# Self-attention of a cross-attention and expert block in 64-row tiles for pairs of heads, causal masks as matmuls with an identity

## What was changed

Self-attention takes the form of cross-attention: q and k are split into two fp32r parts, 32 rows of products and 3 for the maximum lie in a 64-row tile, and two heads (r = 0, 1) share the array. A slot of the maxima now holds one block of queries for two heads, up to 512 keys each, so the first half of the rows has 8 slots a unit instead of 16 of one head each, the second half 16 as before; one DVE reduce reads both heads. The masks stay matmuls of a 128-row bf16 identity and come behind both matmuls of a pair, with no `tile_position`. The rows of the maxima go in by one copy on ACT and one on DVE a unit (before: three and one), through `pair_rows`, which cross-attention uses already. The constant rows are set by GpSimd and not by DMA, and the steps of `way` for the second half take turns in the two slots of the maxima. Exponentials and values stay as they are.

```diff
+def slots2(half):
+
+    return [(qb, t, c) for qb in range(QB) for t in range(PAIRS) for c in range(half + 1)]
+
+
+def width2(half, qb, c):
+
+    return ((qb + 1) * P, True) if c == half else (QH, False)
...
-        side += [("max", u, t) for t in range(HG * QB)]
+        side += [("max", u, x) for x in slots2(u // NG)]
         if u:
 
-            side.insert(len(side) - HG * QB + AHEAD, ("rows", u - 1, 0))
+            side.insert(len(side) - len(slots2(u // NG)) + AHEAD, ("rows", u - 1, 0))
     side.append(("rows", UNITS - 1, 0))
     main = [(w, u, x) for u in range(UNITS) for kt in range(kts2(u // NG) + 1)
-            for w, x in ([("score", (kt, h)) for h in range(HG)] if kt < kts2(u // NG) else [])
+            for w, x in ([("score", (kt, t)) for t in range(PAIRS)] if kt < kts2(u // NG) else [])
...
-    way = [(0, 1800), (2500, 2000), (6000, 3500), (10500, 3500), (15500, 700), (18000, 1400), (20500, 1300),
-           (23000, 1900)]
+    way = [(0, 1800), (2500, 2000), (6000, 3500), (10500, 3500), (15500, 700), (18000, 1500), (20500, 2100)]
...
-                columns = (half * QB + x % QB + 1) * P
-                now = start + pe(columns + P)
-                dve = max(dve, now + HANDOVER) + vector(columns)
-                if x == HG * QB - 1:
-                    ready["parts", u] = dve + 1000
+                w0, diagonal = width2(half, x[0], x[2])
+                now = start + 60 + pe(w0) + 600 * diagonal
+                dve = max(dve, now + HANDOVER) + vector(2 * w0)
+                if x == slots2(half)[-1]:
+                    ready["parts", u] = dve + 1500
...
-                now = start + pe(columns + P * (x[0] >= half * QB))
-                act = max(act, now + HANDOVER) + scalar(columns)
-                scores = scores[1:] + [act + HANDOVER]
+                now = max(start, scores[1]) + 60 + pe(columns) + 600 * (x[0] >= half * QB)
+                for _ in range(2):
+                    act = max(act, now + HANDOVER) + scalar(columns)
+                    scores = scores[1:] + [act + HANDOVER]
...
-        k2parts = nc.dram_tensor("k2parts", [PARTS, P, N], BF16, kind="Internal").ap()
-        q2parts = nc.dram_tensor("q2parts", [PARTS, P, N], BF16, kind="Internal").ap()
+        k2parts = nc.dram_tensor("k2parts", [SPLIT, P, N], F32, kind="Internal").ap()
+        q2parts = nc.dram_tensor("q2parts", [SPLIT, P, N], F32, kind="Internal").ap()
...
+        Q20, K20, Q21, _, K21 = shared(("Q20", [P, H // 2, QH], F32R), ("K20", [P, H // 2, QH], F32R),
+                                       ("Q21", [P, H // 2, QH], F32R), ("between", [P, B1 - 3 * H * QH], BF16),
+                                       ("K21", [P, H // 2, QH], F32R))
+        q2s, k2s = (Q20, Q21), (K20, K21)
...
-                    for j in range(PARTS):
-                        for i in range(PARTS):
-                            r = (PARTS * j + i) * HD
-                            put(dst[half][r:r + HD, :, :], src[j if k else i], S[t + f"_in{half}"])
+                    for j in range(SPLIT):
+                        for i in range(SPLIT):
+                            src = parts[j if k else i, :, n].rearrange("(t r d) n -> r d t n", r=2, d=HD)
+                            for r in range(2):
+                                row = 64 * r + (SPLIT * j + i) * HD
+                                put(dst[half][row:row + HD, :, :].bitcast(F32), src[r], S[t + f"_in{half}"])
...
+            def fixed_rows(dst, value):
+                for r in range(2):
+                    for t in range(0, H // 2, 2):
+                        pool.memset(dst[64 * r + TERMS:64 * r + 64, t:t + 2, :].bitcast(F32), value)\
+                            .then_inc(S["fixed2"], 1)
+
+            pool.wait_ge(S["av_done"], APU * (UNITS - 2))
+            fixed_rows(Q20, 0.0)
+            fixed_rows(K20, 1.0)
+            for t in ("q2stored", "k2stored"):
+                pool.wait_ge(S[t], 16)
+            fixed_rows(Q21, 0.0)
+            pool.wait_ge(S["av_done"], APU * UNITS)
+            fixed_rows(K21, 1.0)
...
-                    kt, h = x
+                    kt, t = x
                     a = ABASE2[u] + kt
-                    if h == 0:
+                    if t == 0:
                         act.wait_ge(S["av_done"], a - STEP + 1)
                     c0 = cols2(half, kt)
-                    n = SBASE2[u] + HG * kt + h
-                    exp_tile(n, PR[:, a % STEP, h, c0:QH], ps[:, score_bank(n), c0:QH])
+                    for h in (2 * t, 2 * t + 1):
+                        n = SBASE2[u] + HG * kt + h
+                        exp_tile(n, PR[:, a % STEP, h, c0:QH], ps[:, score_bank(n), c0:QH])
...
-                    for h in range(HG - 1):
-                        act.activation(q2s[half][ROWS1:ROWS2, g * HG + h, :],
-                                       ps[32 * h:32 * h + PARTS, 2 * (n % 2), :], ACT.Copy)\
-                           .then_inc(S["shift2_rows"], 1)
+                    act.activation(q2s[half][TERMS:ROWS, PAIRS * g:PAIRS * (g + 1), :],
+                                   ps[TERMS:ROWS, 2 * (n % 2):2 * (n % 2) + 2, :], ACT.Copy).then_inc(S["shift2_rows"], 1)
...
-                    for f, r, parts, done in ((fq, rq, q3s, "q2_p3"), (fk, rk, k3s, "k2_p3")):
-                        link(dve.tensor_copy(parts[:, 0, :], f))
-                        link(dve.tensor_tensor(r, f, parts[:, 0, :], ALU.subtract))
-                        link(dve.tensor_copy(parts[:, 1, :], r))
-                        dve.tensor_tensor(parts[:, 2, :], r, parts[:, 1, :], ALU.subtract).then_inc(S[done], 1)
+                    dve.wait_ge(read, freed)
+                    for t, f, parts in (("q2", fq, qparts2), ("k2", fk, kparts2)):
+                        dve.tensor_copy(parts[:, 0, :], f).then_inc(S[t + "_h"], 1)
                 else:
-                    for part, j in (("_r1", 0), ("_p3", 1)):
-                        yield
-                        for t, (f, r, parts) in (("q2", splits[1][0]), ("k2", splits[1][1])):
-                            dve.wait_ge(S[t + f"_p{j + 1}"], 1)
-                            dve.tensor_tensor(parts[:, 2, :] if j else r, r if j else f, parts[:, j, :],
-                                              ALU.subtract).then_inc(S[t + part], 1)
-                dve.wait_ge(S["v2_proj"], half + 1)
+                    yield
+                for t, f, parts in (("q2", fq, qparts2), ("k2", fk, kparts2)):
+                    dve.wait_ge(S[t + "_h"], half + 1)
+                    dve.tensor_tensor(parts[:, 1, :], f, parts[:, 0, :].bitcast(F32), ALU.subtract).then_inc(S[t + "_l"], 1)
...
-                    h, qb = divmod(t, QB)
-                    w = (half * QB + qb + 1) * P
+                    qb, pair, c = t
+                    w, diagonal = width2(half, qb, c)
                     dve.wait_ge(S["p1_ready"], n + 1)
-                    tile = ps[:, bank:bank + 2, :].rearrange("p a n -> p (a n)")
-                    dve.tensor_reduce(C32[:, h, qb:qb + 1], tile[:, 0:w], AX.X, ALU.max, negate=True)\
+                    dve.tensor_reduce(PM2[:, 2 * pair:2 * pair + 2, qb, c], ps[:, bank:bank + 2, 0:w], AX.X, ALU.max)\
                        .then_inc(S["p1_free"], 1)
-                    if t == TILES - 1:
+                    if t == slots2(half)[-1]:
                         dve.wait_ge(S["p1_free"], n + 1)
-                        negated_maxima_parts(None)
+                        negated_maxima_parts(PM2[:, :, :, :])
                 if what == "rows":
                     dve.wait_ge(S["p1_ready"], n + 1)
-                    dve.tensor_copy(q2s[half][ROWS1:ROWS2, g * HG + 3, :],
-                                    ps[96:96 + PARTS, bank, :]).then_inc(S["p1_free"], 1)
+                    dve.tensor_copy(q2s[half][64 + TERMS:64 + ROWS, PAIRS * g:PAIRS * (g + 1), :],
+                                    ps[64 + TERMS:64 + ROWS, bank:bank + 2, :]).then_inc(S["p1_free"], 1)
...
-                    h, qb = divmod(x, QB)
-                    head = g * HG + h
-                    q0 = (half * QB + qb) * P
+                    qb, t, c = x
+                    w, diagonal = width2(half, qb, c)
                     fill(n)
-                    for a in range(0, q0 + P, 512):
-                        w = min(512, q0 + P - a)
-                        pe.matmul(ps[:, bank + a // 512, 0:w], q2s[half][0:PROD, head, qb * P:(qb + 1) * P],
-                                  k2s[a // QH][0:PROD, head, 0:w], start=True, stop=True)
-                    pe.matmul(ps[:, bank + q0 // 512, q0 % 512:q0 % 512 + P], identb[:, :], maskq[:, :],
-                              start=False, stop=True, skip_group_check=True).then_inc(S["p1_ready"], 1)
+                    for r in (1, 0):
+                        row = slice(64 * r, 64 * r + 64)
+                        i = pe.matmul(ps[:, bank + r, 0:w], q2s[half][row, PAIRS * g + t, qb * P:(qb + 1) * P],
```

(95 more changed lines are left out.)

96 lines of the change are left out of this document (47 added, 49 removed).

## The program it belongs to

```python
x = x + cross_attention(layernorm(x), ctx, ctx)
# the expert block, on layernorm(x) =: z
nx = layernorm(z) * ln1_w + ln1_b
q, k, v = split(nx @ Wqkv + bqkv)                   # 16 heads of 8
scores = einsum('bqhd,bkhd->bhqk', q, k) / sqrt(8)
attn = softmax(where(causal, scores, finfo.min))    # 1024 x 1024 a head
z = z + (einsum('bhqk,bkhd->bqhd', attn, v).reshape(...) @ Wo + bo)
return x + z + moe(layernorm(z) * ln2_w + ln2_b)    # 8 experts, top 2
```

## Where the time went without the edit

| what | before |
|---|---|
| time, median of 3 | 1548.96 us |
| profiled execution: time, span | 1551.91 us, 1550.1 us |
| busy over the span: PE, DVE, ACT | 92%, 79%, 68% |
| mean granted clock of TensorE | 0.929 |
| 1200 to 1260 us: granted clock by 20 us | 0.62, 0.59, 0.68 |
| 1200 to 1260 us: PE busy of 20 us | 9.87, 15.46, 16.81 |
| 1260 to 1280 us: DMA share | 0.91 |
| 1380 to 1400 us: PE, DVE, ACT busy of 20 us | 17.29, 0.55, 16.40 |
| self-attention's maxima: DVE reduces, busy, mean | 128, 91.8 us, 753 ns |
| weight load of 64x128 fp32 in cross-attention, mean | 186 ns, 197 ns |
| weight load of bf16, 99x128 and 72x128, mean | 105 ns, 106 ns |
| exponentials of 128x512 in self-attention: count, mean | 96, 605 ns |

### Its profile

The page is one execution under the profiler, slowest core; times in us unless marked ns, Lnnn a source line. Parts: engine busy times, 40 slices in busy tenths (PEclk is TensorE's granted clock), DMA queues, the critical chain, the costliest instruction groups (busy, mean ns, idle before and its releaser), DMA issues.

```text
span 1550.1 us, 26997 instructions
## 1 busy us (share of the span) xinstructions
PE 1424.1 (92%) x11216; PEld 566.5 (37%) x11216; DVE 1226.4 (79%) x1438; ACT 1059.2 (68%) x1879; POOL 66.1 (4%) x80
## 2 busy tenths in 40 slices
PE   5678889999999999999999999999889688888999
PEld 3344333333333333333333333333222343333333
DVE  5899979999999999999999999996220767853433
ACT  1110578888888888888888888887888244675333
POOL 8000600000000000000000000000000000000000
PEclk7575799999999999999999999999999587999999
DMA  6131430000034000005200001000024170000000
GB/s 221 57 97 34 65 48 1 1 8 1 1 45 49 1 8 1 1 2 65 29 1 8 1 2 23 1 1 1 1 38 55 36 157 10 0 1 1 1 0 14
DMA packets 25112, 42.34 MB, mean 27 GB/s; under 512 B 4382, under 2 KB 16646, under 8 KB 24350
## 3 DMA queue, kind: packets, MB, share of 16 engines
q1 hardware_dynamic: 24526, 39.83, 13.1%
q10 hardware_dynamic: 464, 0.79, 0.2%
HBM read 30.90 MB, written 9.70 MB: 26 GB/s over the span
## 4 chain that ended last, share of the span: by engine, by line
DVE 50%; PE 42%; ACT 4%; issue 3%; DMA 1%; ACTq 0%; SPq 0%; DVEq 0%
DVE PM L932 43%; PE ps L1140 11%; PE ps L1105 8%; PE ps L1094 4%; PE ps L1456 4%; PE ps L1425 3%; DVE C L1039 3%; ACT PR L689 2%; PE ps L1414 2%; PE ps L1381 2%; PE ps L1118 2%; PE ps L1400 2%; ACT flat L748 1%; PE ps L1224 1%; ACT PR L632 1%
## 5 line engine op out<-in xcount | busy, mean ns | idle before, releaser
L932 DVE TENSOR_REDUCE PM<-ps 128x2 f32<-128x1024 f32 (+1 forms) x832 | 971.4, 1184 | 42.4 <-PE ps L1094 37.1
L632 ACT ACTIVATE PR<-ps 128x512 f32<-128x512 f32 (+3 forms) x1592 | 841.8, 583 | 186.2 <-PE ps L1105 104.8
L1094 PE MATMUL ps<-KS,QU 64*128 64x512 f32 (+1 forms) x1664 | 576.2, 471 | 35.4 <-DVE PM L932 23.6
L1105 PE MATMUL ps<-QU,KS 64*128 64x512 f32 x1400 | 514.1, 447 | 0.0
L1140 PE MATMUL ps<-PR,Vf 128*32 128x256 f32 (+1 forms) x6000 | 508.2, 409 | 2.9 <-issue 2.5
L1105 PEld LDWEIGHTS ps<-QU,KS 64*128 64x128 f32 x1400 | 212.1, 186 | 291.0 <-ACT PR L632 272.0
L1094 PEld LDWEIGHTS ps<-KS,QU 64*128 64x128 f32 x1664 | 234.8, 197 | 80.1 <-DVE PM L932 46.2
L1140 PEld LDWEIGHTS ps<-PR,Vf 128*32 128x32 f32 x6000 | 120.5, 108 | 262.9 <-issue 146.3
L1039 DVE TENSOR_REDUCE C<-ps 128x1 f32<-128x128 f32 (+7 forms) x128 | 91.8, 753 | 29.4 <-PE ps L1383 28.1
L689 ACT ACTIVATE PR<-ps 128x1024 f32<-128x1024 f32 x100 | 95.0, 1024 | 13.7 <-PE ps L1118 13.7
L760 ACT ACTIVATE PR<-ps,b1c 128x512 f32<-128x512 f32 x64 | 43.9, 687 | 82.4 <-PE ps L1425 82.4
(11 more groups left out here) (159 smaller groups left out, 632.7 us busy)
## 6 DMA issues: line engine op xcount, KB each, us to landing
KS<-kparts SPq DMA_DIRECT2D x24, 400.2 KB
kparts<-K SPq DMA_DIRECT2D x12, 512.0 KB, 3.2
ctxT<-in_ctxT SPq DMA_DIRECT2D x12, 256.0 KB, 4.7
KS<-kparts SPq DMA_DIRECT2D x96, 32.0 KB
flat<-q2parts SPq DMA_DIRECT2D x18, 128.0 KB
flat<-k2parts SPq DMA_DIRECT2D x18, 128.0 KB
flat<-in_fc1T SPq DMA_DIRECT2D x1, 2048.0 KB
flat<-in_fc2T SPq DMA_DIRECT2D x1, 2048.0 KB
```

What stands on the lines that cost most here:

```text
L632: act.activation(dst, src, ACT.Exp).then_inc(S["exp_done"], 1)
L932: dve.tensor_reduce(PM[:, 2 * t:2 * t + 2, qb, i], ps[:, bank:bank + 2, 0:cwidth(i)], AX.X, ALU.max)\
L1094: return pe.matmul(ps[:, use_bank(n) + r, 0:cwidth(i)], QU[row, u % 3, t, qb * P:(qb + 1) * P], keys[g % 2][row, t, i * CW:i * CW + cwidth ...
L1105: pe.matmul(ps[:, score_bank(n), :], keys[(u // NHALF) % 2][row, t, kt * P:(kt + 1) * P], QU[row, u % 3, t, :], start=True, stop=True, til ...
```

## A guess before measuring

No engine was taken to rule self-attention alone, with ACT's exponentials setting the pace after 1380 us. Masks about +25 us, pairs -6, DVE and staging -6 gave +13 us: 1562 us, range 1535 to 1586.

## Timing with the edit

Run time went up by 2.8%.

The kernel after takes 1598.65 us (median of 4 runs, 1583.46 to 1604.01) against 1551.44 us (4 runs, 1544.17 to 1555.71): a ratio of 1.028, interval 1.0236 to 1.0325. It is slower, by 47 us at the medians and 43 us by the ratio; the forecast was 1562 us, at most 1586 us.

A forecast was written before the change was run, and what follows sets the result against it.

The forecast's parts named there:

- A pair saves about 0.1 us, 9 us in all: Self-attention, PE: a full 64-row pair takes 0.335 us against 0.44 us unpaired; off-diagonal pairs save 6 us, diagonal 3 at best.
- DVE and the staging give some 9 us: Self-attention: 96 instead of 128 DVE reduces save some 5 us; one split part less and longer-row staging about 4 us.
- The switch to the mask costs 26 to 38 us of PE work, two thirds of it in time: Self-attention: 128 round trips from 64-row pair to 128-row mask, 0.2 to 0.3 us each, some two thirds on the path.
- the sum: Self-attention, two thirds of each: about +25 us masks with the lower clock, -6 pairs, -6 DVE and staging: +13 us.
- The clock was taken as given: Self-attention before 1260 us: granted clock near 0.6, so more than two thirds of the switch cost lies on the path there.
- nothing would be paid in the tail, since ACT bounds it: End of self-attention, after 1380 us: ACT's exponentials set the pace, so the mask switches cost nothing there.

## Looking back

### Why the prediction missed

The forecast was right on the side, slower, and on several of its steps, but it gave +13 us, within 1535 to 1586 us; measured were +47 us at the medians and 1598.65 us. The main cause of the measured outcome is TensorE's clock. From the first maximum to the experts the profiled executions took 206.3 and 253.5 us. PE's work reckoned at full clock (its busy time less half of what ran at half clock) makes 5.6 us of the difference, its idle time 1.1 us, and 40.4 us were lost because more of the work ran at half clock (1.2 GHz instead of 2.4 GHz); in the experts behind it another 4.2 us were lost that way. The other executions agree: the mean clock was 0.905 over four after the change and 0.929 over 27 before it, 302 us at half clock against 221 us, which costs at most 41 us.

**"A pair saves about 0.1 us, 9 us in all": held.** A pair of 512 columns took 0.335 us in cross-attention, two unpaired bf16 ones 0.44 us. After the change the rows of a pair without a mask are these:

```profile
1342.02 0.50 PE L1415 MATMUL ps<-K,Q 64*128 64x512 f32 x2
...
1342.36 0.40 PE L1439 MATMUL ps<-Q,K 64*128 64x512 f32 x2
```

0.34 us from start to start. With the masks left out of both kernels, PE's work at full clock was 126.6 us in the old form and 118.2 us in the new one, 8.4 us less, nearly the 9 us expected.

**"DVE and the staging give some 9 us": small, and worth nothing.** DVE's busy time for the reduces fell from 91.8 to 89.5 us, though their durations add up to 4.6 us less (128 of 753 ns, then 96 of 956 ns), and 8 small reduces of 0.20 us came on top. The first reduce of the second half came 8.2 us earlier (1270.83 us instead of 1279.03 us), where the very first maximum was already 2.8 us ahead; the last maximum came 6.5 us later than before. The lead was lost in between.

**"The switch to the mask costs 26 to 38 us of PE work, two thirds of it in time": mis-sized, and the time does not follow it.** It put the cost of the new form into the geometry. The switch is there: a full pair with its two masks takes 0.64 us instead of 0.56, one of 128 columns 0.48 us (0.26 to the masks, 0.22 for them). The masks, switches and all, were 18.9 us of PE's work before and 32.9 us after (each kernel with them less the same without): 14.0 us more, not 26 to 38. Less the 8.4 us saved by the pairs, PE's work rose by 5.6 us where the sum had about 23. And the time does not follow it. With masks written as 64-row matmuls, so that no geometry changes, PE had 21 us less to do and the kernel took 1597.65 us, as long as it did with the switch (1598.65 us). Without masks it took 1582.91 us, 33 us of PE work for 16 us of time.

**The clock was taken as given: this is the step that failed, and it made the miss.** The sum knew that the clock was near 0.6 before 1260 us and added a few us for it, as if the clock belonged to the stretch. In the runs it changed with what PE was given to do: some 40 us where the sum had a few. In the kernel before, leaving out the masks took 18.9 us of work from PE and the time stayed (ratio 1.0015, interval 0.9988 to 1.0042), for the clock of the stretch with maxima fell from 0.82 to 0.66. In the reordered kernel (the new form, the same instructions with fewer head scores left for the end; see below), 20.8 us of bf16 matmuls whose results are overwritten were added ahead of the maxima and the time did not rise (1578.84 us against 1583.03 us), for the clock of that stretch rose from 0.69 to 0.85; over all executions the time at half clock fell from 284 to 230 us. Both go against a sum of PE durations, in both directions. The Trainium skill, "TensorE: Matmul & The Clock Gate", Part 1, puts it so: "the default state is throttled, and activity releases the throttle." The trace agrees as far as added work raised the clock and removed work lowered it. But PE's busy share does not order the stretches: 168.11 of 193.00 us came with a clock of 0.85, 181.83 of 206.41 us in the same kernel without the added matmuls with 0.69, 138.95 of 170.73 us before the change with 0.82, and 149.68 of 181.68 us without its masks with 0.66.

How much a kernel's own runs differ goes the same way where the runs lie far apart. The runs of four kernels, time in us and mean granted clock (the first is the old kernel made to leave as many head scores for the end as the new one, the last the reordered kernel with each pair of maxima computed twice):

```
before, with as long a tail as after: 1560.52 0.936   1566.77 0.929   1576.77 0.921   1582.53 0.916
after, reordered:                     1572.77 0.918   1581.91 0.910   1584.14 0.907   1587.67 0.906
after:                                1583.46 0.912   1596.70 0.911   1600.61 0.903   1604.01 0.895
after, reordered, maxima twice:       1576.80 0.931   1588.06 0.923   1599.70 0.908
```

In each of these, the lower the clock, the longer the run; in the kernel before, whose runs lie closer together, the order is looser (1547.92 us at 0.926, 1557.88 us at 0.928). 0.01 of the mean clock is 32 us at half clock out of 1580, so at most 16 us; in the first kernel 0.020 came with 22 us.

**The order of the work was not looked at.** The diff changed the constants by which the order is reckoned, 600 ns for each masked place. The greedy order then took maxima first and left 88 head scores instead of 58 behind the last maximum, where only the exponentials of 0.6 us and the values go on. With 250 ns in place of 600, and the same instructions, the kernel (the reordered one) took 1583.03 us, 15.6 us less; and the old kernel, made to leave 88 as well, took 1571.77 us, a ratio of 1.0112 (1.0045 to 1.0179). So about a third of the loss is the order's by the medians, though the intervals of the kernel after and of the reordered one touch (1.0236 to 1.0325, 1.0127 to 1.0246). The order's part and the clock's overlap. In the new form part of the longer tail ran at half clock: with 88 head scores in it the tail took 53.9 us in the old form and 73.5 us in the new one, 1.7 and 18.2 us of them lost to half clock. The kernel after, tail, at full clock and from 1420 us on at half:

```profile
1396.00:1420.00 24.00, 21.10 (x137) 8.10 (x135) 0.55 (x2) 16.64 (x39) 0.00 (x0) 1.00 0.00 1
1420.00:1450.00 30.00, 28.72 (x113) 9.17 (x112) 0.55 (x2) 14.59 (x31) 0.00 (x0) 0.51 0.00 1
```

ACT had set the pace of this stretch before. At half clock PE does: ACT was busy for 14.59 of 30 us. The forecast had said that nothing would be paid in the tail, since ACT bounds it; here that held only as long as the clock was full.

**What stays open** is which trait of the new form lets the clock fall. The weight loads of its 64-row fp32r matmuls (a mean of 230 and 231 ns in self-attention, 183 ns where the clock was full and 291 ns where it was halved, against 105 ns for the bf16 ones before) and the pairs whose second half waits for ACT are candidates; neither was shown. Repeating the pairs of maxima instead of adding bf16 identities gave half-clock work of 74.1 us in that stretch, between 115.3 and 46.4 us, and did not decide it. The type of the matmuls, their 64 rows and their waits were not varied one by one. Nor was the new form run in exactly the old order: the reordered kernel leaves 48 head scores behind, not 58.

### What to carry to other kernels

Where a stretch of a profile runs below full clock, add up PE's durations at full clock and the loss to half clock apart: here 18.9 us of work taken from PE were given back by the clock in full, and 20.8 us of added work were free. Compare the mean clock of all executions too, since one profiled execution can be 14 us from the median. When a diff changes the constants of an ordering model, count what the new order leaves for the tail before costing the instructions. And a stretch that another engine bounds by a small margin can be bounded by PE once the clock halves, as the tail was here.

### What the runs showed of the hardware that was not expected

- PE busy for 20.00 of 20 us by the profile, at a granted clock of 0.50 (64-row fp32r pairs and values, 1280 to 1300 us of the reordered kernel). A PE that the profile calls busy did not bring the clock back there.
- Two 64-row masks behind a 64-row pair let the next matmul start 0.04 us later, two 128-row ones 0.21 us, at full clock.
- 20.8 us of matmuls whose result is thrown away cost no time that can be measured: the ratio to the kernel before was 1.0181 with them and 1.0187 without.
